# The adjacency of a two-layer graph network: transposed on VectorE, summed from a second load

## What was changed

The load lays the adjacency out in blocks of 32 rows per group of 32 partitions, in runs of 128 elements in place of 512, so that VectorE's transpose of 32x32 blocks gives `a_t` directly. TensorE's transposes, and ScalarE's copy out of their bank, are gone. Nodes are dealt to partitions in another order, and each load and store is four DMAs of 32 partitions. Row sums are taken by ScalarE from a second load of the adjacency (`nat`, whole rows of 1024). `p_hi` is rounded on ScalarE, `p_lo` is formed on GpSimd, `pf` has two buffers; `h0_hi` is rounded on ScalarE from a second ReLU. TensorE does the values of the tile before ahead of the aggregation.

```diff
-    adj_v = adj.rearrange("b (c r p) (h m) -> b c h p r m", c=NC, p=P, h=MH)
-    x_v = x.rearrange("b (r p) d -> b p r d", p=P)
-    out_v = out.rearrange("b (c r p) d -> b c p r d", c=NC, p=P)
+    G, R, W = 4, 32, Q // 4
+    adj_v = adj.rearrange("b (c q k r) (h g w) -> b c h g r (q k) w", c=NC, q=G, k=QT, r=R, h=MH, g=G)
+    nat_v = adj.rearrange("b (c g k r) m -> b c g r k m", c=NC, g=G, k=QT, r=R)
+    x_v = x.rearrange("b (c g k r) d -> b c g r k d", c=NC, g=G, k=QT, r=R)
+    out_v = out.rearrange("b (c g k r) d -> b c g r k d", c=NC, g=G, k=QT, r=R)
+    LOAD = 16 * G
...
-        rows = sb("rows", [P, MH, QT, Q])
+        rows = sb("rows", [P, MH, G * QT, W])
+        nat = sb("nat", [P, 2, 2, N])
         a_t = sb("a_t", [P, NC, KT, Q])
...
-        scrap = sb("scrap", [P, Q])
-        rsum = sb("rsum", [P, NC, MH, QT])
-        rsum2 = sb("rsum2", [P, QT])
+        rsum = sb("rsum", [P, KT])
...
-        pf = sb("pf", [P, Q])
+        pf = sb("pf", [P, 2, Q])
...
+        def sum_steps(s, layer0, layer1):
+            if not layer0:
+                return []
+            if layer1:
+                return [s // 2] if s % 2 else []
+            return {5: [0], 6: [1], 7: [2, 3], 9: [4], 11: [5], 13: [6], 15: [7]}.get(s, [])
...
-                sp.dma_start(rows[:, h], adj_v[a, c, h]).then_inc(rows_in[h], 16)
+                for g in (0, 2, 1, 3):
+                    sp.dma_start(rows[R * g:R * g + R, h], adj_v[a, c, h, g]).then_inc(rows_in[h], 16)
+            def load_nat(a, u):
+                pair = slice(2 * (u % 2), 2 * (u % 2) + 2)
+                for g in (0, 2, 1, 3):
+                    sp.dma_start(nat[R * g:R * g + R, u % 2],
+                                 nat_v[a, u // 2, g][:, pair]).then_inc(nat_in[u % 2], 16)
             def load_x(a, c):
-                half = slice(QT * c, QT * c + QT)
-                sp.dma_start(x_in[:, half], x_v[a][:, half]).then_inc(x_got[c], 16)
+                for g in (0, 2, 1, 3):
+                    sp.dma_start(x_in[R * g:R * g + R, QT * c:QT * c + QT],
+                                 x_v[a, c, g]).then_inc(x_got[c], 16)
...
+                load_nat(0, 0)
+                load_nat(0, 1)
...
-                    sp.wait_ge(tr_done, nth(TILES, a, s))
-                    sp.wait_ge(rsum_ready, nth(TILES, a, s))
+                    sp.wait_ge(a_t_ready, nth(TILES, a, s))
                     load_rows(a + c, 1 - c, t // QT)
+                    sp.wait_ge(rsum_ready, nth(KT, a, s // 2))
+                    load_nat(a + c, 2 * (1 - c) + t // QT)
...
+                    for g in range(G):
+                        sp.dma_start(out_v[ob, 1 - c, g], o_sb[R * g:R * g + R, :, :]).then_inc(stored, 16)
...
+                if layer1:
+                    pool.wait_ge(p_hi_ready, nth(TILES, b, s))
+                    pool.tensor_tensor(p_lo[:, s % 2], pf[:, s % 2], p_hi[:, s % 2],
+                                       ALU.subtract).then_inc(p_lo_ready, 1)
...
+                act.wait_ge(ah_done, nth(TILES, a - 1, KT + r))
+                act.activation(h0_hi[:, r], x_in[:, r], ACT.Relu,
+                               bias=nmr0[:, r // QT, r % QT:r % QT + 1],
+                               scale=rstd0[:, r // QT, r % QT:r % QT + 1]).then_inc(h0_hi_ready, 1)
+            def row_sums(a, k):
+                u = k // 2
+                act.wait_ge(nat_in[u % 2], nth(2, a, u // 2, LOAD))
+                act.wait_ge(rinv0_ready, nth(NC, a - 1, k // QT))
+                act.activation(nat[:, u % 2, k % 2], nat[:, u % 2, k % 2], ACT.Copy,
+                               accum_out=rsum[:, k:k + 1]).then_inc(rsum_ready, 1)
+            def tile_hi(a, s):
+                act.wait_ge(a_t_ready, nth(TILES, a, s))
+                act.activation(a_hi[:, s % 2], a_t[:, s // KT, s % KT], ACT.Copy).then_inc(a_hi_ready, 1)
...
-                if s == 0 and layer1:
-                    row_sums(b, TILES - 1)
-                elif s > 0 and layer0 and not (s in (3, 4) and layer1):
-                    row_sums(a, s - 1)
+                for k in sum_steps(s, layer0, layer1):
+                    row_sums(a, k)
                 if t == 0 and (layer0 if c else layer1):
                     n = a if c else b
@@ -507,17 +530,19 @@
                         if k == 0:
                             act.wait_ge(ah_done, nth(TILES, n, (s - 1) % TILES))
                         act.activation(g_hi[:, k], agg[:, k], ACT.Copy).then_inc(g_hi_ready, 1)
+                if layer1:
+                    if not layer0 and s > KT:
+                        act.wait_ge(pv_done, nth(TILES, b, s - 2))
+                    act.wait_ge(p_ready, nth(TILES, b, s))
+                    act.activation(p_hi[:, s % 2], pf[:, s % 2], ACT.Copy).then_inc(p_hi_ready, 1)
                 if layer0 and not first:
-                    act.wait_ge(p_ready, nth(TILES, a - 1, s))
-                    tile_of_a(a, s)
-                    act.wait_ge(a_t_ready, nth(TILES, a, s))
-                    act.activation(a_hi[:, s % 2], a_t[:, c, t], ACT.Copy).then_inc(a_hi_ready, 1)
+                    tile_hi(a, s)
...
-                dve.wait_ge(ah_done, nth(TILES, a - 1, KT + r))
-                dve.tensor_copy(h0_hi[:, r], hf[:, r % 2]).then_inc(h0_hi_ready, 1)
...
-            def tile_lo(a, s):
-                dve.wait_ge(a_hi_ready, nth(TILES, a, s))
-                dve.tensor_tensor(a_lo[:, s % 2], a_t[:, s // KT, s % KT], a_hi[:, s % 2],
-                                  ALU.subtract).then_inc(a_lo_ready, 1)
+            def transpose_tile(a, s):
+                c, t = s // KT, s % KT
+                if t % QT == 0:
+                    dve.wait_ge(rows_in[t // QT], nth(NC, a, c, LOAD))
+                cols = slice(R * (t % QT), R * (t % QT) + R)
+                dve.transpose(a_t[:, c, t].rearrange("p (k q r) -> p k q r", k=QT, q=G),
+                              rows[:, t // QT, :, cols].rearrange("p (q k) r -> p k q r", q=G),
+                              ).then_inc(a_t_ready, 1)
...
+                if s in (4, 5):
+                    half = slice(QT * (s - 4), QT * (s - 4) + QT)
+                    dve.tensor_tensor(xb[:, half], x_in[:, half],
+                                      b0_all[:, None, :].to_broadcast([P, QT, C]),
+                                      ALU.add).then_inc(xb_ready, 1)
...
-                    dve.wait_ge(p_lo_ready, nth(TILES, b, s - 1))
-                    dve.tensor_tensor(pf[:, :], score_bank(s, layer0), a_t[:, c, t],
+                    dve.wait_ge(p_lo_ready, nth(TILES, b, s - 2))
+                    dve.tensor_tensor(pf[:, s % 2], score_bank(s, layer0), a_t[:, c, t],
                                       ALU.mult).then_inc(p_ready, 1)
+                    if layer0:
+                        dve.wait_ge(p_ready, nth(TILES, b, s))
+                        transpose_tile(a, s)
...
-                    if not layer0 and s > KT:
-                        dve.wait_ge(pv_done, nth(TILES, b, s - 2))
-                    dve.wait_ge(p_ready, nth(TILES, b, s))
-                    dve.tensor_copy(p_hi[:, s % 2], pf[:, :]).then_inc(p_hi_ready, 1)
...
-                if layer1:
-                    dve.wait_ge(p_hi_ready, nth(TILES, b, s))
-                    dve.tensor_tensor(p_lo[:, s % 2], pf[:, :], p_hi[:, s % 2],
-                                      ALU.subtract).then_inc(p_lo_ready, 1)
+                    dve.memset(pad[:, :], 0.0)
...
-                    dve.wait_ge(rsum_ready, nth(TILES, n, (s - 1) % TILES))
-                    dve.tensor_tensor(rsum2[:, :], rsum[:, 1 - c, 0], rsum[:, 1 - c, 1],
-                                      ALU.add).then_inc(rsum2_ready, 1)
-                    dve.wait_ge(rsum2_ready, nth(NC, n, 1 - c))
-                    dve.reciprocal(rinv0[:, :], rsum2[:, :]).then_inc(rinv0_ready, 1)
-                if layer0 and not first:
-                    tile_lo(a, s)
+                    half = QT * (1 - c)
+                    dve.wait_ge(rsum_ready, nth(KT, n, half + QT - 1))
+                    dve.reciprocal(rinv0[:, :], rsum[:, half:half + QT]).then_inc(rinv0_ready, 1)
+                if layer0:
+                    dve.wait_ge(a_hi_ready, nth(TILES, a, s))
+                    dve.tensor_tensor(a_lo[:, s % 2], a_t[:, c, t], a_hi[:, s % 2],
+                                      ALU.subtract).then_inc(a_lo_ready, 1)
...
-                def bank_t_free_before():
-                    if end_before and not first:
-                        kind, n, x = end_before
-                        pe.wait_ge(lo_ready[kind], nth(EVENTS[kind], n, x))
-                    elif s == 0:
-                        pe.wait_ge(a_t_ready, nth(TILES, b, TILES - 1))
-                    elif layer0:
-                        pe.wait_ge(a_t_ready, nth(TILES, a, s - 1))
+                def bank_t_free_for(kind, n, x):
+                    if kind == "y" and x == 0:
+                        pe.wait_ge(v_lo_ready, nth(KT, n - 1, KT - 1))
```

(146 more changed lines are left out.)

3 lines of the change are left out of this document (removed).

## The program it belongs to

```
h  = relu(layernorm(x))
x1 = x + (adj @ (h @ W0 + b0)) / adj.sum(-1)
h1 = relu(layernorm(x1))
w  = adj * exp((h1 Wq^T + bq) @ (h1 Wk^T + bk)^T)
out = x1 + (w / w.sum(-1)) @ (h1 Wv^T + bv)
```

## Where the time went without the edit

| | before |
|---|---|
| time, median of 3 (lowest to highest) | 829.0 us (828.88 to 830.88) |
| span of the profiled execution | 829.3 us |
| TensorE busy | 776.2 us (94%) |
| VectorE busy | 621.1 us (75%) |
| ScalarE busy | 467.5 us (56%) |
| GpSimd busy | 158.9 us (19%) |
| granted TensorE clock, 60 to 830 us | 0.98 to 1.00 |
| TensorE busy in 255 to 355 us (100 us) | 96.36 us |
| TensorE busy in the first 60 us / the last 75 us | 41.80 us / 65.86 us |
| HBM read / written | 43.26 MB / 8.39 MB |
| a load of a quarter of an adjacency (1024 KB), issue to landing | 5.0 us |
| VectorE cast `p_hi` / residual `p_lo`, mean of one | 0.517 us / 0.751 us |

### One profiled run, no edit

The page is one execution under the profiler, slowest core; times in us unless marked ns, Lnnn a source line. Parts: engine busy times, 40 slices in busy tenths (PEclk is TensorE's granted clock), DMA queues, the critical chain, the costliest instruction groups (busy, mean ns, idle before and its releaser), DMA issues.

```text
span 829.3 us, 14407 instructions
## 1 busy us (share of the span) xinstructions
PE 776.2 (94%) x4704; PEld 677.4 (82%) x4704; DVE 621.1 (75%) x1393; ACT 467.5 (56%) x945; POOL 158.9 (19%) x167
## 2 busy tenths in 40 slices
PE   5878999999999999999999999999999999999897
PEld 3667889787897878788897888978788797888786
DVE  5579777877777867868677877777778787775775
ACT  4256556565665655656565655656566566565331
POOL 2122301312031311304013130131202222020200
PEclk9699999999999999999999999999999999999999
DMA  6132112121210213102221121212111121200000
GB/s 215 58 114 83 51 52 78 51 77 51 91 54 32 76 51 126 51 0 76 101 76 51 51 76 51 76 51 76 51 53 73 51 76 52 70 8 1 26 26 25
DMA packets 35737, 51.97 MB, mean 63 GB/s; under 512 B 1664, under 2 KB 19328, under 8 KB 35712
## 3 DMA queue, kind: packets, MB, share of 16 engines
q1 hardware_dynamic: 35712, 51.65, 18.7%
HBM read 43.26 MB, written 8.39 MB: 62 GB/s over the span
## 4 chain that ended last, share of the span: by engine, by line
PE 75%; DVE 12%; issue 8%; ACT 3%; POOL 1%; DVEq 0%; POOLq 0%; DMA 0%; ACTq 0%; SPq 0%
PE bank_s L752 7%; PE bank_s L754 6%; PE bank_s L753 6%; PE bank_t L854 6%; PE agg L752 6%; PE agg L753 6%; PE agg L754 6%; PE att L752 6%; PE att L754 6%; PE att L753 6%; PE bank_t L752 5%; PE bank_t L753 4%; PE bank_t L754 4%; DVE h_hi L537 2%; DVE p_hi L686 2%
## 5 line engine op out<-in xcount | busy, mean ns | idle before, releaser
L752 PE MATMUL att<-v_hi,p_hi 128*128 128x258 f32 x512 | 155.3, 303 | 11.3 <-DVE p_lo L695 11.3
L434 ACT ACTIVATE a_t<-bank_t 128x512 f32<-128x512 f32 x128 | 76.4, 597 | 139.3 <-PE bank_t L854 125.7
L754 PE MATMUL att<-v_hi,p_lo 128*128 128x258 f32 x512 | 144.9, 283 | 0.0
L753 PE MATMUL att<-v_lo,p_hi 128*128 128x256 f32 x512 | 144.8, 283 | 0.0
L491 ACT ACTIVATE bank_s<-bank_s,gk 128x512 f32<-128x512 f32 x121 | 80.1, 662 | 101.2 <-PE bank_s L754 97.6
L561 DVE TENSOR_TENSOR a_lo<-a_t,a_hi 128x512 fp32r<-128x512 f32 x128 | 92.1, 719 | 47.9 <-ACT a_hi L515 47.1
L655 DVE TENSOR_TENSOR pf<-bank_s,a_t 128x512 f32<-128x512 f32 x121 | 83.4, 689 | 59.2 <-ACT bank_s L491 57.2
L752 PEld LDWEIGHTS att<-v_hi,p_hi 128*128 128x128 f32 x512 | 97.0, 189 | 16.2 <-issue 13.5
L752 PE MATMUL agg<-a_hi,h_hi 128*128 128x512 f32 x256 | 103.1, 403 | 2.7 <-DVE a_lo L561 2.7
L753 PE MATMUL agg<-a_lo,h_hi 128*128 128x512 f32 x256 | 101.8, 398 | 0.0
L754 PE MATMUL agg<-a_hi,h_lo 128*128 128x512 f32 x256 | 101.7, 397 | 0.0
(11 more groups left out here) (141 smaller groups left out, 1568.0 us busy)
## 6 DMA issues: line engine op xcount, KB each, us to landing
rows<-in_adj_dram SPq DMA_DIRECT2D x32, 1024.0 KB, 5.0
x_in<-in_x_dram SPq DMA_DIRECT2D x16, 512.0 KB, 4.0
out_dram<-o_sb SPq DMA_DIRECT2D x16, 512.0 KB, 3.0
x<-in_L_gnn_W_dram SPq DMA_DIRECT2D x1, 256.0 KB, 8.8
x<-in_L_gnn_Wq_w_dram SPq DMA_DIRECT2D x1, 256.0 KB, 9.0
x<-in_L_gnn_Wk_w_dram SPq DMA_DIRECT2D x1, 256.0 KB, 9.0
x<-in_L_gnn_Wv_w_dram SPq DMA_DIRECT2D x1, 256.0 KB, 7.2
b_all<-in_L_gnn_b_dram SPq DMA_DIRECT2D x1, 128.0 KB, 7.5
```

Source lines behind the costliest of these rows:

```text
L434: act.activation(a_t[:, s // KT, s % KT], bank_t[:, :], ACT.Copy).then_inc(a_t_ready, 1)
L752: pe.matmul(dst, l_hi, r_hi, start=start, stop=False)
L753: pe.matmul(dst[:, 0:n], l_hi, r_lo, start=False, stop=False)
L754: return pe.matmul(dst, l_lo, r_hi, start=False, stop=stop)
```

## Timing with the edit

Change in run time: +1.1%.

| | before | after |
|---|---|---|
| time, median | 829.1 us | 840.6 us (838.5 to 841.6, 4 runs) |
| ratio to before, 95% interval | | 1.0107 (1.0071 to 1.0143) |
| span of the profiled execution | 829.3 us | 836.7 us |

The account below looks back on a forecast made before the run. TensorE was taken to bound the kernel, 96.36 us busy of a graph's 100. Transposes -56, waits -10, order +10, start +5 and last graph's first half +5 took 829 to 783 us, range 763 to 808.

Parts of the forecast that it names:

- the transposes: On TensorE, a tile's four transposes cost 0.44 us; taking them off saves 56 us for 128 tiles.
- waits of 10 us in front of them: TensorE's waits before the transposes, 7.5 us in four graphs, worth up to about 13 us over seven; 10 in the sum.
- the weight chain: Exp 0.66, product about 0.69, ScalarE rounding 0.63, GpSimd residual 1.30: 3.5 to 3.7 us with handovers, mostly off the path.
- the new order on TensorE: Aggregation after the values makes g_hi and y products later at the change of half: perhaps 1.4 us a graph, 10 us.
- start and tail: Start, smaller runs and doubled adjacency load: 5 us more; last graph's first half, without aggregation: 0.8 us in 7 steps, 5 us.
- just fits: While both layers run, TensorE's 4.1 us of other work between scores and residual covers the chain's 3.5 to 3.7 us.
- The forecast's own way to a slower kernel: GpSimd's late residual takes over 2 us; values wait 0.8 us in some 112 steps, about 850 us; chance of slower 0.09.
- VectorE's transpose: On VectorE, it should cost about what other 512-wide passes do, near 0.7 us, while the 0.517 cast and 0.751 residual leave.

## Afterwards

### Why the prediction was wrong

It said: the transposes, 56 us on TensorE, and waits of 10 us in front of them go; their new home on VectorE and the weight chain over ScalarE and GpSimd (exp, product, rounding p_hi, residual p_lo) lie off the path; the new order on TensorE costs 10 us at the change of half, start and tail 5 each. That made 783 us; it took 840.6.

**The main cause is the order on TensorE: the change puts the attention values of the tile before ahead of its aggregation.** With the aggregation put back in front and all else of the change kept, the kernel took 802.4 us, 3.6% less than the kernel before, which took 833.0 us beside it (ratio 0.9638, 0.9613 to 0.9663). The change as it stands has the ratio 1.0107. So the order costs it 0.047 of 829 us, 39 us. The same new order put alone into the kernel before made it 2.8% slower, 855.2 us against 832.9. The forecast had priced the order at 10 us, at the change of half alone, and put what it does in every other step at nothing, since the weight chain "just fits". This is the step that failed, and it turned the sign.

**It costs in two places.** First, at the change of half. The timeline of the changed kernel there (start us, us, engine, line, operation, idle time before it and what ended it):

```profile
327.10 0.39 PE L776 MATMUL agg<-a_hi,h_hi 128*128 128x512 f32 x1
...
328.25 0.39 PE L778 MATMUL agg<-a_hi,h_lo 128*128 128x512 f32 x1
...
328.69 1.09 ACT L532 ACTIVATE g_hi<-agg 128x512 fp32r<-128x512 f32 x2 [2.36 <-PE agg L778]
...
329.32 1.29 DVE L725 TENSOR_TENSOR g_lo<-agg,g_hi 128x512 fp32r<-128x512 f32 x2 [1.42 <-ACT g_hi L532]
...
329.66 0.63 ACT L538 ACTIVATE p_hi<-pf 128x512 fp32r<-128x512 f32 x1
...
330.37 1.29 POOL L405 TENSOR_TENSOR p_lo<-pf,p_hi 128x512 fp32r<-128x512 f32 x1 [4.94 <-ACT p_hi L538]
...
330.66 0.39 PE L776 MATMUL bank_t<-w_hi,g_hi 128*128 128x256 f32 x1 [0.63 <-DVE g_lo L725]
```

```profile
333.26 0.36 PE L776 MATMUL att<-v_hi,p_hi 128*128 128x258 f32 x1 [0.90 <-DVE o_sb L759]
```

The last aggregation starts at 327.10, after 12 value matmuls. ScalarE stands 2.36 us for it; g_hi, g_lo, then p_hi and the output scaling behind them in the queues are all late, and TensorE pays 0.63 and 0.90 us. With the aggregation first, the same place looks so:

```profile
316.01 0.50 PE L776 MATMUL agg<-a_hi,h_hi 128*128 128x512 f32 x1
...
317.69 1.09 ACT L532 ACTIVATE g_hi<-agg 128x512 fp32r<-128x512 f32 x2 [0.88 <-PE agg L778]
...
318.32 1.29 DVE L725 TENSOR_TENSOR g_lo<-agg,g_hi 128x512 fp32r<-128x512 f32 x2
...
320.30 0.28 PE L776 MATMUL bank_t<-w_hi,g_hi 128*128 128x256 f32 x1
```

From the end of the scores (last product at 325.24 and at 315.71) g_hi starts 3.45 us later in the change and 1.98 us later here, and the y products (bank_t from g_hi) find g_lo ready. Restoring the order in these two steps of 16 alone brought 824.8 us (ratio 0.9898): 17 of the 39 us, where 10 had been priced.

Second, the values ask for p_lo 1.36 us earlier in every step: six matmuls of 512 columns, whose starts are 0.23 us apart, no longer stand in between. The forecast had counted 4.1 us of other work against a chain of 3.5 to 3.7 us and said that it just fits. It fits only where the queues of ScalarE and GpSimd are empty. ScalarE sums rows for 1.05 us ahead of p_hi in every second step, and GpSimd takes its work in order. The worst place, one per graph, in the changed kernel:

```profile
350.47 0.63 ACT L538 ACTIVATE p_hi<-pf 128x512 fp32r<-128x512 f32 x1 [1.79 <-DVE pf L685]
...
351.15 1.29 POOL L425 TENSOR_TENSOR x<-x,bv_all 128x512 f32<-128x512 f32 x1
...
352.40 2.83 POOL L371 TENSOR_TENSOR xb<-x_in,b_all 128x1024 f32<-128x1024 f32 x1
...
355.18 1.45 POOL L405 TENSOR_TENSOR p_lo<-pf,p_hi 128x512 fp32r<-128x512 f32 x1
...
356.78 0.55 PE L776 MATMUL att<-v_hi,p_hi 128*128 128x258 f32 x1 [1.70 <-POOL p_lo L405]
```

The input p_hi is there at 351.10; GpSimd comes to p_lo 4 us later, behind two bias additions, and TensorE waits 1.70 us. A mean time of one instruction, right at 1.30 us, doesn't show this. With the old order in the two steps TensorE waited 16.5 us for p_lo in 255 to 655 us, with the old order everywhere 6.0. The split of the remaining 22 us between these waits and what follows from them wasn't measured singly.

**Some of it came as a slower clock.** Behind this wait of 1.70 us the granted clock fell in five graphs (rows in the last section). Its mean over the runs was 0.974 in the change and 0.9845 with the old order; the share that is missing, times the run time, is 21.9 and 12.4 us. So about 9 of the 39 us are clock, an estimate that holds if TensorE bounds the kernel all along. With the old order in the two steps only, the mean was still 0.975, so most of this lies in the other steps. But the order costs without it too: alone in the kernel before it took 23 us more at a mean clock of 0.988, higher than the 0.982 beside it.

**The forecast's own way to a slower kernel was near by its number only.** It had the values waiting for p_lo some 0.8 us in each of 112 steps, for a GpSimd residual of over 2 us, and about 850 us. The residual took 1.27 to 1.46 us in all 128, and TensorE waited for it 30 times, 25.8 us over the whole span; the wait was for its place in the queue and for the order on TensorE.

**Other causes.** That GpSimd is the wrong engine for p_lo: with p_lo back on VectorE, behind a p_hi still made on ScalarE, the kernel took 866.4 us (ratio 1.0423), with VectorE standing 29.4 us for p_hi and 19.4 us in four waits of unknown cause, in 255 to 655 us. So that move isn't the way out; it doesn't rank the two engines. That the second load slows all: with it done only at the start, the kernel took 838.4 us (ratio 1.0070), with one graph at 99.0 us, no less than with the load. VectorE's transpose was priced right, 0.711 us where 0.7 was expected. The Trainium skill, "VectorE: DVE Perf Modes", section "The three transpose paths", says that VectorE transposes in blocks of 32x32 only; the kernel's layout in blocks is made for that, and the trace shows such an instruction of 512 columns at about the time of any other pass.

**The saving was too high as well.** With one transpose of four left in the kernel before, it took 811.6 us, 21 less than the 833.0 beside it, where 42 were priced. Without the 10 us for the order the forecast's sum is 773 us; with the old order the change took 0.9638 of 829, 799 us, so 26 us of the miss aren't the order's. With the old order the seven graphs took 650.0 us in place of 687.2, 37 us less (one graph 98.8 to 93.1): TensorE at 96% busy still had other engines' chains close behind it.

**Start and tail** were priced at 10 us and cost 8.0 (6.0 and 2.0), but the start's cause, the smaller runs and the doubled load, isn't borne out for the load: with it done only at the start of the first graph, the start was 1.3 us shorter only. What the trace shows between 47 and 86 us is ScalarE's waits for the transposed tile, 17.2 us in all, and TensorE's for a_lo, 7.0 us: VectorE now transposes, waits for ScalarE's rounding, and only then forms the residual, in turn within each step. That wasn't tried by a run of its own, and so this cause is argued.

### What to carry to other kernels

Taking work off the busiest engine pays only as far as the results that it asks for next are there in time. Before an order of independent blocks is changed, note for each who waits for its result and behind what that consumer then stands in its own queue; here swapping two blocks of about equal length (1.4 us each) was worth 39 us. And when a change bundles a move and a reorder, try them apart: the move was good and the order hid it.

### What the runs showed of the hardware

VectorE's a_lo, with both inputs in SBUF, took 0.69 us alone (in the kernel before) and 1.28 us beside GpSimd's p_lo (in the changed one):

```profile
404.18 0.69 DVE L561 TENSOR_TENSOR a_lo<-a_t,a_hi 128x512 fp32r<-128x512 f32 x1 [0.22 <-ACT a_hi L515]
```

```profile
324.13 1.30 POOL L405 TENSOR_TENSOR p_lo<-pf,p_hi 128x512 fp32r<-128x512 f32 x1 [3.09 <-ACT p_hi L538]
...
324.70 1.28 DVE L750 TENSOR_TENSOR a_lo<-a_t,a_hi 128x512 fp32r<-128x512 f32 x1
```

Over all 128 its median was 1.138 us in the changed kernel and 0.686 us with p_lo moved off GpSimd. The Trainium skill, "SBUF — State Buffer", section "Who interferes with whom", says that a VectorE instruction with two SBUF inputs contends with a GpSimd instruction that reads SBUF; the trace agrees. It doesn't explain the slowdown: in the kernel with the old order a_lo was as long (mean in 255 to 655 us 1.11 us, in the change 1.10), and that kernel was the fastest.

The granted clock differed with the order. Between 90 and 745 us the changed kernel had five stretches below full speed, each right behind the wait of 1.7 us for p_lo, one per graph, for instance this one, behind the wait at 356.78 (columns as in the busy times above):

```profile
355.00:360.00 5.00, 3.30 (x13) 3.01 (x13) 4.50 (x8) 3.44 (x7) 4.11 (x4) 0.66 0.21 50
```

Behind the wait in that stretch matmuls of 512 columns start 0.43 us apart (359.28 against 358.85), at the level of 1.2 GHz, where they do 0.23 us apart at 2.4 GHz. In the kernel before there were two such stretches, each behind a wait of 1.86 us for v_lo. With the aggregation first no stretch of 5 us in the same range was below 0.97; the mean of 255 to 655 us rose from 0.98 to 1.00. The Trainium skill, "TensorE: Matmul & The Clock Gate", section "The HAM clock gate", says that the slow clock is the default and activity releases it, which fits a drop right after waits.
